# Window attention of the L1 feed-forward blocks: mask added by TensorE, both score halves in one PSUM bank

**Profile.** The page is one execution under the profiler, slowest core; times in us unless marked ns, Lnnn a source line. Parts: engine busy times, 40 slices in busy tenths (PEclk is TensorE's granted clock), DMA queues, the critical chain, the costliest instruction groups (busy, mean ns, idle before and its releaser), DMA issues.

```text
span 4488.2 us, 63108 instructions
## 1 busy us (share of the span) xinstructions
PE 3921.3 (87%) x22638; PEld 1898.3 (42%) x22640; DVE 2977.4 (66%) x7850; ACT 2431.5 (54%) x4181; POOL 1225.1 (27%) x1835
## 2 busy tenths in 40 slices
PE   8899968988899988888886778889998999969999
PEld 5222335555432235555553324555554334333343
DVE  4899566677579967776345994666666883278732
ACT  3477644666447765666446553445453673326732
POOL 1100023333220013333112663111113333442334
PEclk8799978898879998999788998899997998979999
DMA  1100002111010011111000000000010100011000
GB/s 55 27 17 16 15 34 72 39 34 41 7 60 20 15 48 44 34 38 29 5 7 5 1 0 9 9 17 17 9 40 21 29 16 1 0 50 27 16 1 10
DMA packets 48336, 104.86 MB, mean 23 GB/s; under 512 B 15220, under 2 KB 15220, under 8 KB 46744
## 3 DMA queue, kind: packets, MB, share of 16 engines
q1 hardware_dynamic: 46872, 99.26, 8.1%
q10 hardware_dynamic: 1152, 1.57, 0.2%
HBM read 41.01 MB, written 1.05 MB: 9 GB/s over the span
## 4 chain that ended last, share of the span: by engine, by line
PE 54%; DVE 27%; ACT 9%; POOL 4%; issue 4%; DMA 1%; ACTq 1%; SPq 1%; POOLq 0%; DVEq 0%
PE PS L511 31%; DVE SM L1274 7%; PE PS L1184 7%; PE PS L1136 5%; DVE AR L2547 3%; PE PS L2743 3%; DVE AR L515 2%; PE PS L1166 2%; ACT AR L1922 1%; ACT PS L2491 1%; PE PS L538 1%; DVE AR L1995 1%; POOL SV L608 1%; ACT AR L518 1%; DVE AR L596 1%
## 5 line engine op out<-in xcount | busy, mean ns | idle before, releaser
L511 PE MATMUL PS<-AR,WS 128*128 128x512 f32 (+1 forms) x2112 | 1071.9, 647 | 79.5 <-DVE AR L515 30.6
L1236 ACT ACTIVATE AR<-PS 128x1024 f32<-128x1024 f32 (+3 forms) x896 | 788.9, 931 | 203.3 <-PE PS L1166 199.2
L1274 DVE TENSOR_REDUCE SM<-PS 128x1 f32<-128x512 f32 x1280 | 803.8, 684 | 70.6 <-PE PS L1136 69.4
L518 ACT ACTIVATE AR<-PS 128x512 f32<-128x512 f32 (+6 forms) x600 | 369.0, 623 | 536.4 <-PE PS L511 413.7
L511 PEld LDWEIGHTS PS<-AR,WS 128*128 128x128 f32 (+1 forms) x2112 | 408.2, 204 | 547.0 <-issue 414.2
L1136 PE MATMUL PS<-AR 51*128 51x512 bf16 (+3 forms) x1792 | 506.9, 382 | 62.2 <-DVE SM L1274 16.7
L1184 PE MATMUL PS<-AR 128*32 128x512 f32 (+3 forms) x3584 | 446.4, 570 | 2.5 <-POOL AR L1326 1.9
L1922 ACT ACTIVATE AR<-AR,SM 128x128 f32<-128x128 f32 x512 | 248.3, 486 | 295.9 <-DVE SM L515 293.1
L1136 PEld LDWEIGHTS PS<-AR 51*128 51x128 bf16 x1792 | 133.1, 94 | 596.3 <-DVE SM L1274 405.3
L511 PE MATMUL PS<-AR,H 115*115 115x128 bf16 (+3 forms) x912 | 211.1, 310 | 103.6 <-DVE TP L2550 37.4
L1166 PE MATMUL PS<-AR 51*128 51x512 bf16 (+3 forms) x1792 | 288.0, 365 | 8.3 <-ACT AR L1236 5.3
(11 more groups left out here) (319 smaller groups left out, 6975.4 us busy)
## 6 DMA issues: line engine op xcount, KB each, us to landing
TP<-RAW SPq DMA_DIRECT2D x512, 64.0 KB, 2.0
AR<-AR SPq DMA_DIRECT2D x720, 32.0 KB
WS<-wall SPq DMA_DIRECT2D x4, 3654.5 KB, 11.1
WS<-wall SPq DMA_DIRECT2D x8, 902.5 KB, 4.5
WS<-wall SPq DMA_DIRECT2D x2, 3334.5 KB, 11.0
WS<-wall SPq DMA_DIRECT2D x1, 2384.0 KB, 8.7
WS<-wall SPq DMA_DIRECT2D x1, 1543.5 KB, 6.0
AR<-AR ACTq DMA_DIRECT2D x48, 32.0 KB
```

The costliest lines, as they stand in the source:

```text
L511: t = e.matmul(o, l, r, start=(n == 0), stop=(n == len(pairs) - 1))
L518: return e.activation(o, i, ACT.Copy, scale=1.0)
L1236: e.activation(pv[:, :, off:512], sv[:, :, off:512], ACT.Exp, scale=scale).then_inc(*F.at_exp.up((s, u, p2)))
L1274: e.tensor_reduce(top, bank(ring(n + g), m), AX.X, ALU.max).then_inc(*F.at_max.up((s, k, i, rr, k0, g)))
```

**Old kernel.**

- time, median of 3 runs (lowest to highest): 4490.06 us (4482.71 to 4502.11)
- profiled execution: time, span of its trace: 4490.06 us, 4488.2 us
- mean granted TensorE clock: 0.909 of full speed
- busy share PE / PEld / DVE / ACT / POOL: 87% / 42% / 66% / 54% / 27%
- mask instructions on VectorE (L1995): x512, first at 738.2 us, last at 2157.1 us
- chain that ended last, over the whole span: PE 54%, DVE 27%, ACT 9%, POOL 4%, issue 4%

**Reference program.**

```python
def local_attention(q, k, v):
    ...
    bk, bv = (look_around(bk), look_around(bv))   # window before + own window
    ...
    sim = jnp.einsum('bhwid,bhwjd->bhwij', bq, bk)
    mask = (i < j) | (i > j + WINDOW) | (j == -1)
    sim = jnp.where(mask, -jnp.finfo(sim.dtype).max, sim)
    attn = jax.nn.softmax(sim, axis=-1)
    out = jnp.einsum('bhwij,bhwjd->bhwid', attn, bv)

def _layer(x, ...):
    h = shift_token(x)
    qkv = h @ wqkv            # then l2norm, scales, rotary with xpos on q and k
    ...                       # local attention, wo, residual, layernorm, GEGLU, residual
```

**Patch.** The mask is added on TensorE: a bf16 matmul of the identity with BAND (repeated for both heads, 256 columns) opens the accumulation in one bank, and the score matmuls add to it. Both heads of a unit are now in one bank; units alternate between banks 0 and 1. The two heads' scores are issued apart, with values(u-4) and a wait between them; the scores of u wait for the exponential of u-2 instead of the mask of u-1. The values' matmuls are issued head by head. VectorE takes one maximum over 128x256 and makes the bias; ScalarE's exponential reads PSUM and writes PW. The VX copies move from ScalarE to VectorE.

```diff
--- before.py
+++ after.py
@@ -1755,8 +1755,8 @@
                 e.memset(h[64:128, 512 * c:512 * c + 1], 0.0)
             e.tensor_copy(h[64:128, first:512 * c + 512], src[64:128, first - 1:512 * c + 511]).then_inc(*F.half_shifted.up(k))
 
-        def top(u):
-            return u // 16 % 2 == 0 and u % 4 == 0
+        def score_at(u):
+            return bank(u % 2, 256).rearrange("p (g t) -> p g t", g=2)
 
         TURNED = bank(2, 256).rearrange("p (g t) -> p g t", g=2)
 
@@ -1829,28 +1829,24 @@
                         mm(e, bank(k), *[(Wg("w2")[:, ts_(m)], GH[m]) for m in range(3)]).then_inc(*F.geglu_down.up((s, g)))
                         free[k] = F.geglu_x.on((s + g // 4, c))
 
-            def scores(u):
+            def scores(u, g):
                 c, r, i = unit(u)
-                z, P = c % 2, [slice(0, 64), slice(64, 128)]
-                own = lambda g: KH[P[g], r, z, 128 * i:128 * i + 64]
-                last = lambda g: own(g) if top(u) else KH[P[g], r, z, 128 * i - 64:128 * i] if i else KB[P[g], r, :]
-                for g in range(2):
-                    e.matmul(bank(g)[0:64, 0:64], QH[P[g], r, z, 128 * i:128 * i + 64], own(g), start=True, stop=True)
-                for g in range(2):
-                    e.matmul(bank(g)[64:128, 0:128], QH[P[g], r, z, 128 * i + 64:128 * i + 128], KH[P[g], r, z, ts_(i)], start=True, stop=True)
-                for g in range(2):
-                    t = e.matmul(bank(g)[0:64, 64:128], QH[P[g], r, z, 128 * i:128 * i + 64], last(g), start=True, stop=True)
-                return t
+                z, sv, top, P = c % 2, score_at(u), c % 2 == 0 and i == 0, slice(64 * g, 64 * g + 64)
+                q, k = QH[P, r, z, ts_(i)], KH[P, r, z, :]
+                if g == 0:
+                    e.matmul(bank(u % 2, 256), H["I"], H["BAND0" if top else "BAND"].unsqueeze(1).to_broadcast([128, 2, 128]), start=True, stop=False)
+                e.matmul(sv[0:64, g, 0:64], q[:, 0:64], k[:, 128 * i:128 * i + 64], start=False, stop=(g == 1 and top))
+                if not top:
+                    e.matmul(sv[0:64, g, 64:128], q[:, 0:64], k[:, 128 * i - 64:128 * i] if i else KB[P, r, :], start=False, stop=(g == 1))
+                return e.matmul(sv[64:128, g, :], q[:, 64:128], k[:, ts_(i)], start=False, stop=(g == 1))
 
             def values(u):
                 c, r, i = unit(u)
-                tb, tile, rows = PTR[u % 3], 4 * (c % 2) + i, slice(0, 64 if top(u) else 128)
-                d = [slice(128 * r + 64 * g, 128 * r + 64 * g + 64) for g in range(2)]
-                o = [bank(3)[64 * g:64 * g + 64, ts_(i)] for g in range(2)]
+                tb, tile, rows = PTR[u % 3], 4 * (c % 2) + i, slice(0, 64 if c % 2 == 0 and i == 0 else 128)
                 for g in range(2):
-                    e.matmul(o[g][:, 64:128], VH[:, tile, d[g]], tb[:, g, 64:128], start=True, stop=True)
-                for g in range(2):
-                    t = e.matmul(o[g][:, 0:64], VX[rows, i, d[g]], tb[rows, g, 0:64], start=True, stop=True)
+                    d, o = slice(128 * r + 64 * g, 128 * r + 64 * g + 64), bank(3)[64 * g:64 * g + 64, ts_(i)]
+                    e.matmul(o[:, 64:128], VH[:, tile, d], tb[:, g, 64:128], start=True, stop=True)
+                    t = e.matmul(o[:, 0:64], VX[rows, i, d], tb[rows, g, 0:64], start=True, stop=True)
                 return t
 
             def fill(n):
@@ -1870,12 +1866,8 @@
                         w.wait_ge(*F.head_sum.on((s, g, 7)))
                     if i == 0 and g % 2:
                         w.wait_ge(*F.head_tail.on((s, g)))
-                    if u:
-                        w.wait_ge(*F.win_masked.on((s, u - 1)))
-                    else:
-                        w.wait_ge(*free[0])
-                        w.wait_ge(*free[1])
-                    scores(u).then_inc(*F.win_score.up((s, u)))
+                    w.wait_ge(*(free[u] if u < 2 else F.win_exp.on((s, u - 2))))
+                    scores(u, 0).then_inc(*F.win_score_one.up((s, u)))
                 if 0 <= u - 4 < UNITS:
                     g, r, i = unit(u - 4)
                     w.wait_ge(*F.win_pt.on((s, u - 4)))
@@ -1884,6 +1876,9 @@
                         w.wait_ge(*free[3])
                     w.wait_ge(*F.win_vx.on((s, g, i)))
                     values(u - 4).then_inc(*F.win_pv.up((s, u - 4)))
+                if 0 <= u < UNITS:
+                    w.wait_ge(*F.win_score_one.on((s, u)))
+                    scores(u, 1).then_inc(*F.win_score.up((s, u)))
                 if 0 <= u - 4 < UNITS:
                     g, r, i = unit(u - 4)
                     if i == 3:
@@ -1901,7 +1896,7 @@
                 dense(second)
                 if u == -1:
                     fill(8)
-            free[0] = free[1] = F.win_masked.on((s, UNITS - 1))
+            free[0], free[1] = F.win_exp.on((s, UNITS - 2)), F.win_exp.on((s, UNITS - 1))
             free[2] = F.win_pt.on((s, UNITS - 1))
 
         def l1f_act(e, w, s, W0):
@@ -1915,21 +1910,14 @@
                     begin(w, s + 1)
                 if 0 <= u < UNITS:
                     g, r, i = unit(u)
-                    nm, pw = NM[u % 8], PW[u % 4]
+                    nm, pw, sv = NM[u % 8], PW[u % 4], score_at(u)
                     rq = RN[:, 64 * (g % 2) + 8 * i + 2 * r:64 * (g % 2) + 8 * i + 2 * r + 2]
                     w.wait_ge(*F.win_bias.on((s, u)))
+                    if u >= 4:
+                        w.wait_ge(*F.win_turned.on((s, u - 4)))
                     for z in range(2):
-                        t = e.activation(pw[:, z, :], pw[:, z, :], ACT.Exp, bias=nm[:, 2 + z:3 + z], scale=rq[:, z:z + 1], accum_out=nm[:, 4 + z:5 + z])
+                        t = e.activation(pw[:, z, :], sv[:, z, :], ACT.Exp, bias=nm[:, 2 + z:3 + z], scale=rq[:, z:z + 1], accum_out=nm[:, 4 + z:5 + z])
                     t.then_inc(*F.win_exp.up((s, u)))
-                if 0 <= u < UNITS and 1 <= u % 16 <= 4:
-                    g, i = u // 16, u % 16 - 1
-                    w.wait_ge(*F.head_v_copied.on((s, g, 3)))
-                    if g:
-                        w.wait_ge(*F.win_pv.on((s, 16 * g - 4 + i)))
-                    t = copy(e, VX[0:64, i, :], VH[0:64, 4 * (g % 2) + i, :])
-                    if i or g % 2:
-                        t = copy(e, VX[64:128, i, :], VH[64:128, 4 * (g % 2) + i - 1, :])
-                    t.then_inc(*F.win_vx.up((s, g, i)))
                 if 0 <= u - 4 < UNITS and u % 4 == 3:
                     g, r, i = unit(u - 4)
                     w.wait_ge(*F.win_pv.on((s, u - 4)))
@@ -1989,14 +1977,9 @@
                     nm, rq = NM[u % 8], RN[:, 64 * (g % 2) + 8 * i + 2 * r:64 * (g % 2) + 8 * i + 2 * r + 2]
                     w.wait_ge(*F.win_score.on((s, u)))
                     w.wait_ge(*F.head_root.on((s, g, 0)))
-                    if u >= 4:
-                        w.wait_ge(*F.win_turned.on((s, u - 4)))
-                    for z in range(2):
-                        t = e.tensor_tensor_reduce(out=PW[u % 4][:, z, :], in0=bank(z, 128), in1=H["BAND0" if top(u) else "BAND"], scale=1.0, scalar=-3.0e38,
-                                                   op0=ALU.add, op1=ALU.max, accum_out=nm[:, z:z + 1])
-                    t.then_inc(*F.win_masked.up((s, u)))
-                    w.wait_ge(*F.win_masked.on((s, u)))
-                    stt(e, nm[:, 2:4], nm[:, 0:2], -1.0, rq, ALU.mult, ALU.mult).then_inc(*F.win_bias.up((s, u)))
+                    e.tensor_reduce(nm[:, 0:2], score_at(u), AX.X, ALU.max, negate=True).then_inc(*F.dve_step.up())
+                    w.wait_ge(*F.dve_step.newest())
+                    e.tensor_tensor(nm[:, 2:4], nm[:, 0:2], rq, ALU.mult).then_inc(*F.win_bias.up((s, u)))
                 if 0 <= u - 1 < UNITS:
                     nm = NM[(u - 1) % 8]
                     w.wait_ge(*F.win_exp.on((s, u - 1)))
@@ -2048,6 +2031,15 @@
                     w.wait_ge(*F.win_turned.on((s, u - 2)))
                     e.tensor_copy(PTR[(u - 2) % 3], TURNED).then_inc(*F.win_pt.up((s, u - 2)))
                 gated(second)
+                if 0 <= u < UNITS and 1 <= u % 16 <= 4:
+                    g, i = u // 16, u % 16 - 1
+                    w.wait_ge(*F.head_v_copied.on((s, g, 3)))
+                    if g:
+                        w.wait_ge(*F.win_pv.on((s, 16 * g - 4 + i)))
+                    t = e.tensor_copy(VX[0:64, i, :], VH[0:64, 4 * (g % 2) + i, :])
+                    if i or g % 2:
+                        t = e.tensor_copy(VX[64:128, i, :], VH[64:128, 4 * (g % 2) + i - 1, :])
+                    t.then_inc(*F.win_vx.up((s, g, i)))
                 for q in range(8):
                     if u == ln_slot(q) + 2:
                         drain(norm[q])
```

**Predicted.** Two in-order engines were taken to share the path, TensorE nearly always busy, VectorE with a little slack. TensorE's 0.32 plus VX copies' 0.1 minus waits' 0.1 gave 0.32 us a unit, times 256 82 us: 4572 us, range 4510 to 4650.

**After the run.** Run time went up by 0.97%.

The changed kernel took 4534.21 us in the median (4531.67 to 4536.81, 4 runs), the kernel before 4487.6 us (4482.71 to 4502.11, 4 runs): a ratio of 1.0097, 95% interval 1.0076 to 1.0119, 47 us slower. The profiled execution took 4527.08 us.

The account below looks back on a forecast made before the run.

Parts of the forecast that it names:

- TensorE gets 0.5 to 0.55 us more a unit: TensorE's added work per unit: separated heads 0.2 us, mask 0.15, values losing pairing 0.1, two more shape changes 0.1.
- values that lose their pairing: On TensorE, the values' matmuls, issued head by head, were to take 0.1 us more a unit.
- changes of shape: On TensorE, two more changes of matmul shape in each unit were to add 0.1 us.
- VectorE's copies cost 0.1 us a unit: VX copies on VectorE: 7.5 times 424 ns in 16 units, 0.2 us a unit, half of it on the path.
- Six tenths of TensorE's added time lie on the path: Of TensorE's added 0.5 to 0.55 us a unit, six tenths were to lengthen the path: 0.32 us.
- The coupling waits give back a third, 26 us: Waits for ScalarE's copies (bank 3) and the mask, 14.8 and 10.3 us in 300; a third credited, 0.1 us a unit.
- The late second head: Second head's scores stand behind the values: VectorE's maximum starts about 0.7 us later; bank 3 waits delay scores too.
- A unit of 3.85 us: Time of each of 256 units in the two touched stretches, from 79 transposed copies in 300 us.

**Why the prediction was right in direction, and too high in size.**

The forecast was 4572 us, 82 us slower; measured were 47 us, within its range of 4510 to 4650. The direction was right. That the number came as near as this is in part luck: some terms of the sum had the wrong sign or form, and their errors went against each other. Point by point:

- **The main cause of the 47 us is that the two heads' scores are issued apart, so that the second head's matmuls run alone on TensorE, the engine that sets the pace.** Interleaved, six score matmuls take 0.38 us; apart, three of one head take 0.37 us. With the heads paired again in the changed kernel (mask on TensorE and VX copies on VectorE kept, one bank a head instead of doubled banks, all scores ahead of the values), the time went from 4534 to 4507 us, 27 us back, although TensorE then had a new wait for the exponentials (33 us in 300). Nothing else that was undone or moved gave anything back: without the mask matmul, with the VX copies back on ScalarE, and with the second head ahead of the values, the changed kernel became slower. Put apart in the kernel before, the heads cost 120 us; all scores moved behind the values with the heads paired cost 23 us, so order is about a fifth of it.
- **What running apart costs is not only its matmul time.** In the kernel before, a mask-sized matmul and three score matmuls of one head, issued ahead of the interleaved six, added 0.43 us a unit to TensorE, 110 us in all, and the time rose by 10 us only (4500 us; clock 0.96 and 0.95). The heads apart with a mask-sized matmul added 0.57 us a unit, 146 us, and cost 77 us (4564 us; clock 0.89 and 0.91). VectorE waited 49 us in 300 for its scores there, and 25 us in the other. How the cost of running apart divides into matmul time, clock and later scores is not shown.
- **TensorE gets 0.5 to 0.55 us more a unit: the total held, by other terms.** In the trace after, the mask takes 0.20 us and the second head's scores 0.37 us, together 0.57. The forecast had 0.15 and 0.2 us, plus 0.1 us for values that lose their pairing and 0.1 us for changes of shape. The values did not get longer (0.38 us before, 0.39 after). The second head was the term that was too small.
- **VectorE's copies cost 0.1 us a unit: wrong in sign.** The forecast charged 26 us for the copies to VX on VectorE. The move alone made the kernel before 22 us faster (4467 us), and undoing it made the changed kernel 23 us slower (4557 us), so without the move the change would have cost about 68 us. This error of 48 us is more than the whole miss of 35: with the right term the sum would have given 34 us, less than was measured. ScalarE's copies, 621 ns each, held about 4.5% of the chain of waits in the first stretch of the kernel before; there they stood ahead of exponentials and of the copy that frees bank 3. VectorE had time for them: with the move alone, its wait for the transposes went from 31.9 to 17.6 us in 300. In the changed kernel most of the 23 us passes through TensorE's clock: with the copies back on ScalarE it stood at 0.89 and 0.90, for 0.94, and the idle time of TensorE was longer by only 5 us. Why the clock followed is not shown.
- **Six tenths of TensorE's added time lie on the path: a fixed share was the wrong form.** The added 0.43 us a unit of the interleaved kind cost a tenth of its 110 us, and the heads apart in the kernel before cost 120 us for 95 us of added time. A share leaves out TensorE's idle time and its clock. In the changed kernel the added work is 129 us in full-speed time, but the two stretches grew by 37 us: TensorE's idle time shrank by 57 us, and its mean granted clock rose from 0.87 and 0.91 to 0.94. That the clock is worth this much is shown by two pairs of runs. The changed kernel without its mask matmul, so with 0.2 us less work a unit, took 4571 us, 36 us more (21 to 37 in its three executions), at a clock of 0.85 and 0.84, with VectorE and ScalarE as busy as with it. And the kernel before with its heads apart took 4610 us, and 4564 us with a mask-sized matmul added, as the clock rose from 0.78 and 0.80 to 0.89 and 0.91. While the heads are apart, the mask matmul more than pays for itself.
- **The coupling waits give back a third, 26 us: not shown, and likely less.** The wait of TensorE for ScalarE's copies fell from 14.8 to 5.4 us in 300, the wait for the mask is gone, but VectorE's wait for scores rose from 14.2 to 31.7 us. The heads apart with a mask-sized matmul cost 77 us and the VX move gives 22; that leaves 8 us of gain for everything else in the change, the doubled banks among it, and each of these figures is uncertain by 7 to 10 us. No run tried the doubled banks alone.
- **The late second head was feared as a cost of its own.** Issued ahead of the values, right behind the first head, it made the changed kernel 60 us slower (4594 us). The values between the heads cover the wait for the first one; without them the second head started 0.52 us after the first instead of 0.37, 38 us in 256 units, and the clock fell to 0.82 and 0.84.
- **A unit of 3.85 us was misread.** 79 transposed copies in 300 us are 3.80 us each, and the whole stretches give 914 us for 256 units, 3.57 us. The sum does not use this figure.

Two rules of the Trainium skill bear on this. "TensorEngine Tiling (Array Packing)", Gotcha 1, says that "Different row tiles cannot access same PSUM bank simultaneously". That rule fits the wait that the changed kernel has between its heads, which share a bank. No run here shows it, because every kernel with both heads in one bank issues them apart; and with a bank for each head and no wait between them, but issued apart, three matmuls took 0.37 us all the same. "SBUF — State Buffer", in the section on the two sides of SBUF, says that VectorE and GpSimd share a pair of ports which one of them holds for its whole instruction. The trace agrees: the VX copies on VectorE take 407 ns at the least and 1380 at the most, and one of 1.38 us began at 1906.15 us while a GpSimd instruction ran from 1905.97 for 1.27 us. All 30 copies of about 1.38 us began 0.17 to 0.18 us behind the start of such a GpSimd instruction, and the copies of 0.41 us, but for two, had none beside them.

What stays open: the kernel with its heads paired again is still 20 us slower than the one before, although it has the VX move's 22 us. Its mask matmuls (0.20 us a unit) and its wait for the exponentials can both be in these 42 us; no run splits them. So the 27 us are what undoing the separation gives back from the changed kernel, and not a share of a sum: the parts of the change do not add up. Nor is it shown what in a stream of matmuls makes the clock fall.

**What to carry to other kernels.**

On TensorE, count concurrent small matmuls as a group: what pairs across row halves takes the time of one, and issuing the halves apart, as this kernel does with both in one bank, gives this up (0.37 us a unit here). When work is moved between engines, ask which one has the path at that moment, not which is busier: copies of 0.62 us on the less busy ScalarE cost more than copies of 0.41 to 1.38 us on VectorE. And where TensorE's granted clock is below 1, a sum of matmul times is not a forecast; read the clock of the stretch beside it, and expect that it moves when the stream of matmuls is changed.

**What the runs showed of the hardware that was not expected.**

- Less TensorE work can take longer: without the mask matmul the changed kernel lost 36 us, with one added the kernel with its heads apart won 45 us. In both pairs the mean granted clock moves with the time: 0.94 to 0.85 and 0.84, and 0.78 and 0.80 to 0.89 and 0.91.
- A busy TensorE can stay at half speed. In the kernel with its heads apart it ran at 0.50, which is 1.2 GHz, from 1855 to 1905 us, busy 5.00 us of 5 in nine of the ten pieces of five microseconds and 4.81 in the first. Before it fell it had waited 0.63 us for VectorE and had run one head's scores at a time. In the changed kernel without its mask matmul it fell from 1.00 to 0.50 between 1915 and 1925 us with no idle time in the records from 1900 us on. "TensorE: Matmul & The Clock Gate" of the Trainium skill, Part 1, says that a hardware block sets the clock "based on how busy the PE has been recently", with two levels. The two levels agree with the 0.50 and 1.00 of these pieces; that being busy brings the full clock back does not agree with this spell, as far as the busy time of the records tells, and the measurement decides.
- One arrangement's matmul time can be nearly free and another's dear: 110 us of TensorE time added with the heads interleaved cost 10 us, and 95 us added by running them apart cost 120 us.
